# Patch embedding with the patches stationary in nine tiles, slots written out one by one, and quantised queries spread by GpSimd

## The edit

The image columns are laid out on the host as nine tiles of 128 patches (tile t holds patches 128t to 128t+127 of all images, 24 chunks of 128 rows of the contraction), and each chunk is one matmul with the 128 patches stationary and 192 weight columns moving. Bias is added by VectorE as it copies the sum out of PSUM. Tiles 0 and 1 are computed ahead of the slots; the 168 matmuls of tiles 2 to 8 lie in slots 0 to 23, eight per slot in the first six and seven in the others. The loop is gone: all slots are written out. Per-array semaphores at the start let the first matmuls run before all weights are in, and 14 matmuls on constants precede them. VectorE masks queries and keys of an image in one instruction (`ek`, 4 x 68 columns), GpSimd spreads the masked queries into `eqbd` itself, after the softmax subtraction, and the full scores are multiplied ahead of the masked ones.

```diff
+WARM = 14
...
-def build(nc, a_x, l_x, text_ids, w_shift_a, w_shift_l, w_mid_a, w_mid_l, tok_vec, tok_bias, vocab,
+PATCH_TILES = BATCH * NPATCH // P
+CHUNKS_K = 24
+CHUNK_ORDER = (0, 1, 2, 3, 4, 7, 8, 11, 12, 13, 14, 15, 5, 6, 9, 10, *range(16, CHUNKS_K))
+PLAIN_CHUNKS = 12
+SUMMED_CHUNKS = 16
+EMBED_AT = {}
+for _n in range((PATCH_TILES - 2) * CHUNKS_K):
+    EMBED_AT.setdefault(_n // 8 if _n < 48 else 6 + (_n - 48) // 7, []).append((2 + _n // CHUNKS_K, _n % CHUNKS_K))
+NORM_AT = {max(b for b, work in EMBED_AT.items() if (t, CHUNKS_K - 1) in work) + 1: t for t in range(2, PATCH_TILES)}
+NORM_AT[0] = 1
+LAST_EMBED = max(EMBED_AT)
...
+def pieces(t):
+
+    for b in range(t * P // NPATCH, ((t + 1) * P - 1) // NPATCH + 1):
+        lo, hi = max(t * P, b * NPATCH), min((t + 1) * P, (b + 1) * NPATCH)
+        yield b, lo - b * NPATCH, lo - t * P, hi - lo
...
-        ps_front, ps_vp, ps_eo = bank[4], bank[5], bank[7]
+        ps_front, ps_vp = bank[4], bank[5]
+        ps_eo = [bank[7][:, 0:D], bank[3][:, 0:D]]
...
         def slots_of(eng, slot):
 
-            for b in range(FIRST):
+            for b in range(BATCH + 1):
                 slot(b, b % 4)
-            with eng.Fori(FIRST, LAST, 4) as b:
-                for m in range(4):
-                    slot(b + m, m)
-            for b in range(LAST, BATCH + 1):
-                slot(b, b % 4)
...
-            def load_images(p):
-
-                sp.wait_ge(sem["emb_mm"], p)
-                sp.dma_start(xa[:], a_x[p] if is_static(p) else a_x[bass.ds(p, 1)].squeeze(0)).then_inc(sem["x_in"], 16)
-                sp.dma_start(xl[:], l_x[p] if is_static(p) else l_x[bass.ds(p, 1)].squeeze(0)).then_inc(sem["x_in"], 16)
-
-            load_images(0)
-            sp.dma_start(wa[:], w_shift_a).then_inc(sem["weights_in"], 16)
-            sp.dma_start(wl[:], w_shift_l).then_inc(sem["weights_in"], 16)
-            sp.dma_start(wma[:], w_mid_a).then_inc(sem["weights_in"], 16)
-            sp.dma_start(wml[:], w_mid_l).then_inc(sem["weights_in"], 16)
...
+            def load_patches(t, part):
+
+                if t >= 2:
+                    sp.wait_ge(sem["emb_mm"], t - 1)
+                if part == 0:
+                    sp.dma_start(xp[:, t % 2, 0:16], a_x[t]).then_inc(sem[f"xa_in{t % 2}"], 16)
+                else:
+                    sp.dma_start(xp[:, t % 2, 16:CHUNKS_K], l_x[t]).then_inc(sem[f"xl_in{t % 2}"], 16)
+
+            load_patches(0, 0)
+            sp.dma_start(wa[:], w_shift_a).then_inc(sem["wa_in"], 16)
+            sp.dma_start(wma[:], w_mid_a).then_inc(sem["wm_in"], 16)
+            sp.dma_start(wml[:], w_mid_l).then_inc(sem["wm_in"], 16)
+            sp.dma_start(wl[:], w_shift_l).then_inc(sem["wl_in"], 16)
+            load_patches(0, 1)
+            sp.dma_start(tok_row[:], tok_vec).then_inc(sem["tok_in"], 16)
+
+            def store_patches(t):
+                sp.wait_ge(sem["emb_done"], t + 1)
+                for b, row, at, n in pieces(t):
+                    sp.dma_start(h0[b * S + row:b * S + row + n, :], tok2[at:at + n, :]).then_inc(sem["emb_out"], 16)
...
                     load_h0(b + 3, 0)
+                if b in NORM_AT and b > 0:
+                    store_patches(NORM_AT[b])
...
+                if b == LAST:
+                    sp.wait_ge(sem["emb_mm"], PATCH_TILES)
...
+            def spread_quantised(b):
+
+                pool.wait_ge(sem["ek_done"], b + 1)
+                for g in range(2):
+                    last = nc.gpsimd.tensor_tensor(
+                        eqbd[:, g, 0:HH * S].rearrange("p (h s) -> p h s", h=HH), ek[:, g, :].unsqueeze(1).to_broadcast([HALF, HH, S]),
+                        head_mask[:].unsqueeze(2).to_broadcast([HALF, HH, S]), ALU.mult)
+                last.then_inc(sem["eqbd_done"], 1)
...
                 if runs(b, 0, BATCH - 2):
...
                     nc.gpsimd.tensor_tensor(sc2[:], sc1[:, 1 - par], smax[:].unsqueeze(2).to_broadcast([P, TILES, S]),
                                             ALU.subtract).then_inc(sem["shifted"], 1)
+                if runs(b, 0, BATCH - 2):
+                    spread_quantised(b + 1)
...
-                if par == 1 and runs(b, 0, BATCH - 5):
-                    embed_rstd(pair(b, m, 2))
-                    embed_affine(pair(b, m, 2))
+                if b in NORM_AT and b > 0:
+                    embed_rstd(NORM_AT[b])
+                    embed_affine(NORM_AT[b])
...
         @block.tensor
         def _(pe):
-            def embed(p, k):
-
+            def embed(t, k):
 
...
-                e = k // 2
-                half = ps_eo[0:HALF, e * 4 * NPATCH:(e + 1) * 4 * NPATCH]
-                for a in range(2 * (k % 2), 2 * (k % 2) + 2):
-                    for c in range(4):
-                        nc.tensor.matmul(half, wa[:, 4 * a + c, e * HALF:(e + 1) * HALF],
-                                         xa[:, :, a:a + 2 * GRID - 1:2, c:c + 2 * GRID - 1:2],
-                                         start=(a == 0 and c == 0), stop=False)
-                    for c in range(2):
-                        last = nc.tensor.matmul(half, wl[:, 2 * a + c, e * HALF:(e + 1) * HALF],
-                                                xl[:, :, a:a + 2 * GRID - 1:2, c:c + GRID],
-                                                start=False, stop=(a == 3 and c == 1))
-                if k == 3:
+                    pe.wait_ge(sem[f"xa_in{t % 2}"], 16 * (t // 2 + 1))
+                    if t >= 2:
+                        pe.wait_ge(sem["emb_copied"], t - 1)
+                if t == 0 and k == 0:
+                    pe.wait_ge(sem["wa_in"], 16)
+                if t == 0 and k == PLAIN_CHUNKS:
+                    pe.wait_ge(sem["w_sum"], 1)
+                if t == 0 and k == SUMMED_CHUNKS:
+                    pe.wait_ge(sem["w_sum"], 2)
+                if k == SUMMED_CHUNKS:
+                    pe.wait_ge(sem[f"xl_in{t % 2}"], 16 * (t // 2 + 1))
+                c = CHUNK_ORDER[k]
+                last = nc.tensor.matmul(ps_eo[t % 2], xp[:, t % 2, c, :], wa[:, c, :] if c < 16 else wl[:, c - 16, :],
+                                        start=(k == 0), stop=(k == CHUNKS_K - 1))
+                if k == CHUNKS_K - 1:
                     last.then_inc(sem["emb_mm"], 1)
-
-            def embed_turn(p, q, second):
-
-                pe.wait_ge(sem["emb_bias"], q + 1)
-                if runs(p, 1, BATCH):
-                    pe.wait_ge(sem["emb_copied"], p)
-                for e in range(2):
-                    last = nc.tensor.transpose(ps_vp[0:2 * NPATCH, D + e * HALF:D + (e + 1) * HALF],
-                                               tokT[:, e, second * 2 * NPATCH:(second + 1) * 2 * NPATCH], ident[0:HALF, 0:HALF])
-                last.then_inc(sem["emb_turned"], 1)
...
             def scores(b, par):
-                pe.wait_ge(sem["eqbd_done"], b + 1)
+                pe.wait_ge(sem["qbd_done"], b + 1)
                 if runs(b, 1, BATCH):
                     pe.wait_ge(sem["score_copied"], b)
-                for into, lhs in ((ps_pred, eqbd), (ps_true, qbd)):
+                for into, lhs in ((ps_true, qbd), (ps_pred, eqbd)):
+                    if lhs is eqbd:
+                        pe.wait_ge(sem["eqbd_done"], b + 1)
                     for g in range(2):
-                        rhs = ek[:, g, :] if lhs is eqbd else qk[:, par, 2 + g, :]
+                        rhs = ek[:, 2 + g, :] if lhs is eqbd else qk[:, par, 2 + g, :]
...
             pe.wait_ge(sem["consts"], 1)
-            pe.wait_ge(sem["w_sum"], 1)
-            for k in range(4):
+            pe.wait_ge(sem["zeroed"], 5)
+            for n in range(WARM):
+                nc.tensor.matmul(ps_spare[:], ones_b[:], zero[:, 0:256].bitcast(BF16), start=True, stop=True)
+            for k in range(CHUNKS_K):
                 embed(0, k)
-            pe.wait_ge(sem["biases_in"], 16 * 9)
+            for k in range(10):
+                embed(1, k)
+            pe.wait_ge(sem["biases_in"], 16 * 7)
...
+            for k in range(10, 16):
+                embed(1, k)
             scores(0, 0)
-            embed(1, 2)
+            for k in range(16, CHUNKS_K):
+                embed(1, k)
...
-                if par == 1 and runs(b, 0, BATCH - 5):
-                    embed_turn(pair(b, m, 2), quad(b, m, 1), m // 2)
-                if runs(b, 0, BATCH - 8):
-                    embed(quad(b, m, 1 if m == 0 else 2), (m + 3) % 4)
-                if is_static(b) and BATCH - 8 < b < BATCH:
+                for t, k in EMBED_AT.get(b, ()):
+                    embed(t, k)
+                if LAST_EMBED < b < BATCH:
                     keep_busy()
...
             def embed_norm(p):
 
+                dve.wait_ge(sem["emb_mm"], p + 1)
+                if p >= 1:
+                    dve.wait_ge(sem["emb_done"], p)
+                nc.vector.tensor_tensor(tok[:], ps_eo[p % 2], tok_row[:, 2, :], ALU.add).then_inc(sem["emb_copied"], 1)
                 dve.wait_ge(sem["emb_copied"], p + 1)
```

(119 more changed lines are left out.)

45 lines of the change are left out of this document (9 added, 36 removed).

## The computation

```python
# 32 images of 3 x 96 x 96: 36 patches of 16 x 16 each, and 32 text tokens: 68 rows of 192 per image
shifts = [(0, 0), (-8, -8), (-8, 8), (8, -8), (8, 8)]
tokens = concatenate([patchify(roll(x, s)) for s in shifts], -1)      # 36 x 3840 per image
h = layernorm(tokens @ W.T + b) * gamma + beta                        # 36 x 192
h = concatenate([h, txt_weight[x_txt]], 1)                            # 68 x 192
q, k, v = split(layernorm(h) @ qkv_w.T + qkv_b)                       # 12 heads of 16
pred = quant(q) @ quant(k).T        # quant: sign and power of two; picks 32 keys per query
attn = softmax(where(in top 32 of pred, q @ k.T / 4, nothing)) @ v
h = h + attn @ proj_w.T + proj_b
# then: two routers pick 4 of 128 matrices per token and stage, tokens are sent through them (FFN)
```

## Where the time went without the edit

| | before |
|---|---|
| median of 3 runs (range) | 1147.29 us (1137.06 to 1151.06) |
| profiled execution, its own time | 1142.62 us |
| span of its trace | 1140.8 us |
| PE busy, all of the span | 916.8 us (80%) |
| PEld busy | 755.9 us (66%) |
| DVE busy | 711.9 us (62%) |
| POOL busy | 513.7 us (45%) |
| ACT busy | 439.9 us (39%) |
| chain that ended last, by engine | PE 52%, issue 17%, DVE 13%, POOL 7%, DMA 4%, ACT 3% |

### One profiled run, no edit

How to read it: one execution, slowest core, us unless ns; L and a number is a source line. 1 busy time by engine, 2 the same in 40 slices (tenths; PEclk the granted TensorE clock), 3 DMA queues, 4 the chain that set the end, 5 groups by cost and what they waited for, 6 DMA issues and landing times.

```text
span 1140.8 us, 22926 instructions
## 1 busy us (share of the span) xinstructions
PE 916.8 (80%) x5919; PEld 755.9 (66%) x5919; DVE 711.9 (62%) x4400; ACT 439.9 (39%) x1370; POOL 513.7 (45%) x728
## 2 busy tenths in 40 slices
PE   3799999999999999876516899978878777769910
PEld 3788888888888876654305689967767434636810
DVE  1188999889989999946854689722424233325533
ACT  0133333333434443336302344422424455638810
POOL 4234554444544454245574610155444665464155
PEclk9798898979888898957557899978979899969965
DMA  6012323232333355113627555534876555458633
GB/s 206 27 36 103 124 99 125 110 124 101 134 114 139 104 177 181 32 27 92 161 73 244 180 157 141 152 116 134 300 285 250 188 188 180 172 186 275 231 111 97
DMA packets 81311, 167.60 MB, mean 147 GB/s; under 512 B 12944, under 2 KB 39376, under 8 KB 79536
## 3 DMA queue, kind: packets, MB, share of 16 engines
q1 hardware_dynamic: 55824, 111.18, 30.6%
q10 hardware_dynamic: 14112, 32.12, 7.4%
q0 software_dynamic: 11264, 23.09, 6.9%
HBM read 84.81 MB, written 81.53 MB: 146 GB/s over the span
## 4 chain that ended last, share of the span: by engine, by line
PE 52%; issue 17%; DVE 13%; POOL 7%; DMA 4%; ACT 3%; another core or an unknown queue 2%; SPq 1%; DVEq 0%; ACTq 0%; POOLq 0%
PE bank L1198 16%; PE bank L1243 10%; PE bank L940 5%; DVE work L1335 5%; PE bank L1186 4%; DVE top L1329 4%; PE bank L998 3%; POOL early L713 3%; PE bank L975 2%; PE bank L944 2%; PE bank L1234 2%; PE bank L1021 2%; PE bank L986 1%; ACT m_y L917 1%
## 5 line engine op out<-in xcount | busy, mean ns | idle before, releaser
L897 ACT ACTIVATE m_y<-bank 64x128 f32<-64x128 f32 x392 | 106.6, 272 | 198.9 <-PE bank L1198 159.9
L1198 PE MATMUL bank<-f_all,place 96*128 (+1 forms) x792 | 161.6, 352 | 22.9 <-issue 12.3
L1335 DVE MATCH_REPLACE8 work<-top,work 128x68 f32<-128x68 f32 x896 | 179.4, 212 | 0.0
L917 ACT ACTIVATE m_y<-bank 64x192 f32<-64x192 f32 x392 | 127.5, 325 | 81.8 <-issue 29.6
L1198 PEld LDWEIGHTS bank<-f_all,place 96*128 96x128 f32 x792 | 127.9, 208 | 36.6 <-issue 19.3
L1243 PE MATMUL bank<-r_all,place 128*128 (+1 forms) x396 | 122.0, 432 | 21.7 <-DVE place L1604 11.0
L1596 DVE COPY place<-bank 96x256 f32<-96x256 f32 x147 | 57.1, 417 | 128.9 <-PE bank L1186 75.9
L1329 DVE MAX8 top<-work 128x8 f32<-128x68 f32 x896 | 129.5, 214 | 5.9 <-ACT tru L777 2.7
L940 PE MATMUL bank<-xa,early 128*96 128x144 f32 x512 | 105.7, 362 | 20.9 <-DVE early L1356 19.0
L1604 DVE COPY place<-bank 128x128 f32<-128x128 f32 x147 | 38.4, 288 | 128.5 <-PE bank L1234 62.0
L720 POOL DMA_INDIRECT slots_g<-early,s_all x68 | 66.8, 982 | 106.4 <-DVE early L1624 89.4
(11 more groups left out here) (188 smaller groups left out, 1783.5 us busy)
## 6 DMA issues: line engine op xcount, KB each, us to landing
early<-slots_x SPq DMA_DIRECT2D x49, 384.0 KB
slots_y<-m_y ACTq DMA_DIRECT2D x49, 384.0 KB
slots_h<-m_y ACTq DMA_DIRECT2D x49, 256.0 KB
early<-slots_g SPq DMA_DIRECT2D x49, 256.0 KB
f_all<-in_f_know SPq DMA_DIRECT2D x16, 768.0 KB
r_all<-in_r_know SPq DMA_DIRECT2D x16, 768.0 KB
slots_x<-zero SPq DMA_DIRECT2D x28, 360.0 KB, 3.1
slots_x<-zero SPq DMA_DIRECT2D x28, 336.0 KB, 3.2
```

The lines of the kernel that those rows point to most:

```text
L897: last = nc.scalar.activation(m_yh[rows, d, t, :], bank[2 + t][rows, h * R:(h + 1) * R], ACT.Copy)
L917: last = nc.scalar.activation(m_y[rows, d, t, :], bank[2 + t][rows, h * D:(h + 1) * D], ACT.Copy)
L1198: last = nc.tensor.matmul(into, m_xT[t][0:HALF, c, :], matrix[:, ..., c * R:(c + 1) * R], start=(c == 0), stop=(c == 1))
L1335: last = nc.vector.match_replace(work[:, par, c, :], top8[:, c, :], work[:, par, c, :], TAKEN)
```

## Expected

TensorE and VectorE were taken as nearly full, so slots shrink until the fuller one stops them. Savings of 24 us (both engines), 8 us (loop) and 6 us (start) sum to 38 us: 1109 us, range 1082 to 1132.

## Measured

New time over old: 0.957, so faster.

The changed kernel takes 1100.18 us (median, 1086.16 to 1109.69) against 1149.17 us for the kernel before on the same chips: a ratio of 0.957, 95% interval 0.951 to 0.964. Ratios and intervals leave out executions over 1.5% longer than the fastest of the same kernel, so a ratio can differ from the quotient of two medians. The profiled execution took 1092.26 us, its span is 1090.4 us, 50.4 us less than that of before.

What follows compares the result with a forecast made beforehand.

Steps and rivals of the forecast that it cites:

- TensorE's saving: Per slot, the embedding falls from 4.56 to 3.95 us and the turning back goes: 0.8 us off 24 slots, 19 us.
- What bounds the slots: In the slots, TensorE and VectorE are nearly full; both get shorter, so slots shrink until the fuller stops them: 24 us.
- VectorE's saving: Per slot, masks and normalisations cost about 0.55 us less: 17 us over 31 slots, not added in full to TensorE's.
- The loop: Entering the loop shows 6.87 us of issue on the chain; with smaller pieces at each turn, 8 us saved.
- The start: First tile's embedding: half as many records, no turn, no ScalarE, fewer arrays awaited; 6 us saved.
- GpSimd's new work: Two more spreads of 867 ns per slot on GpSimd, busy 57.3 of 120 us, so there is room.
- The strongest rival: VectorE's next search waits 1.15 us for later masked scores in all 31 slots: 36 us lost, 1145 us; no separate chance.

## Review

### Why the prediction was right

The prediction was 1109 us, from a saving of 38 us; measured were 1100 us and 49 us. A slot is the stretch from the start of one image's top-32 search to the start of the next. The main cause of the gain is that both engines that filled the slots got less to do at once, TensorE most of all: slots 0 to 23 went from 13.52 to 12.25 us, 30.6 of the 50.4 us between the two traces. With TensorE's saving alone given back, by multiplying patches with zeros in the same slots, the slots took 13.32 us, and the kernel took 1134 us where the changed kernel is estimated at 1105 us on that chip (0.957 times the 1154 us of the kernel before).

- **What bounds the slots.** That TensorE and VectorE are both nearly full, so that the slot shrinks until the fuller one stops it, held. Starting from the old kernel with its loop written out (13.21 us per slot), letting GpSimd spread the masked queries gave 12.90 us, and the new patches on top of that 12.25 us. Cutting VectorE's work alone gave 0.31 us of its 0.56 where the embedding ran; in the slots behind it, one at a low clock left out, it gave 0.59 us. Now VectorE sets the plain slots: 11.26 of 11.4 us busy at the full clock. What the prediction did not have is the granted clock: with TensorE's saving given back, slots at a clock of 1.00 still took 11.5 to 12.4 us, and those at 0.86 to 0.88 took 12.5 to 13.8, where the changed kernel took 11.5 us at 0.85 (slots without a normalisation, all three). As these rows read, most of what TensorE's cut brings is room for the stretches at the lower clock.
- **TensorE's saving** was mis-sized, by half: 0.8 us per slot were taken off. The price of a record was taken from a matmul of other shape, 0.28 us; the embedding's own record costs 0.220 us, so 14 cost 3.1 us, and with the turns gone the saving is about 1.7 us per slot. It did not all come through, because VectorE stops the slot first. The prediction counted a smaller saving than there was and a larger share of it that arrives, 24 us of 19 + 17 for both engines; of about 41 + 17 us, 27.0 arrived. So it is partly luck that the sum came out close (27.0 is 30.6 us in slots 0 to 23 and 3.9 in slots 24 to 30, less the 7.5 that the loop written out gave alone). The Trainium skill, "Perfetto Trace Analysis", section "Identifying the Most-Contended Engine", says that the matmul busy share does not tell how near TensorE is to its limit. The traces agree in part: 98.9% before and 96.0% after between 240 and 360 us, while a slot's embedding became 1.7 us shorter; but at 99.7% (between 100 and 300 us, with the saving given back) it did set most of the slots.
- **VectorE's saving** was right: 0.55 us per slot forecast; 0.56 us from the masks, and over slots 0 to 15 its busy time per slot fell from 12.36 to 11.79 us.
- **The loop**: 8 us were forecast for writing it out, about right, but for a wrong reason, which is luck. The 6.87 us of "issue" on the chain was taken for the entry into the loop. The same step is in the kernel after, which has no loop:

```profile
104.48 5.01 issue
109.53 1.20 POOL sc L672
```

  It ends in GpSimd's addition of the masked scores, whose group on the page after shows what it waits for, ScalarE's step behind the search (90.6 us in 32 slots), not for the loop:

```profile
L672 POOL TENSOR_TENSOR sc<-work,tru 128x476 f32<-128x476 f32 x32 | 38.0, 1187 | 90.6 <-ACT work L827 90.6
```

  What the loop cost at its turns are slots of 15.0 to 15.5 us where others of the kind took 13.4; VectorE's wait there has no name in the trace of before (engine, line, releaser: us in total, times, longest, between 60 and 430 us) and is missing with the loop written out:

```profile
DVE h1b L1343 <- issue: 7.7, 4, 2.0
```

  Written out alone, the slots became 7.5 us shorter in sum, and the kernel 0.3 to 10 us (ratio 0.9912 to 0.9997). The four turns account for 3.8 us of the 7.5, since the slot after each turn had been shorter; 4.3 us lie in two other slots, of 16.7 and 14.4 us, that had a low granted clock before. Whether the turns brought those two about is not shown.
- **The start** was mis-sized most: 6 us forecast, 13.8 us measured. With the loop alone written out the first search started at 57.3 us instead of 60.0, so 11 us are the new start's. Before, 96 records of the first four images ran from 19.0 to 34.7 us and were followed by ScalarE's bias, the turn and a copy; now 48 records run from 10.3 to 19.1 us, and VectorE takes their sum straight from PSUM. Starting early was worth little: with all arrays awaited first, the first search came 2.9 us later. The other 8 us are put down to the shorter series; no run takes its parts one by one, or leaves out the 14 matmuls on constants.
- **GpSimd's new work**, for which it was said to have room, held: two spreads of 865 ns for the 867 forecast, and 70.7 of 120 us busy between 240 and 360 us. The Trainium skill, "GPSIMD Engine Reference", section "3.1 Elementwise — side-by-side cycle accounting", states about 2.6 cycles per element for such an operation with two inputs, 2.2 ns as an estimate with the page's clock of 1.2 GHz; the trace agrees, 865 ns for 408 elements, 2.1 ns each, in bf16 as in float32.
- **The strongest rival**, that the search would wait for the later masked scores in every slot, 36 us, did not happen: VectorE waited for copied scores 1.1 us in all between 60 and 430 us, and from the second search on GpSimd's spread ended 2.9 to 6.9 us ahead of it. VectorE's wait, in the same columns as above:

```profile
DVE top L1329 <- ACT tru L792: 1.1, 2, 0.9
```

What stays open is the price of the spread alone in the changed kernel: with VectorE masking the spread queries again the kernel took 1119 us in one execution and 1134 to 1140 us in three at a lower granted clock, and a run with TensorE's slack filled took 1122 us; whether the slack brings the lower clock was not settled. So TensorE's cut without VectorE's has no clear number either.

### What to carry to other kernels

When two engines each fill a repeating slot, price both: a cut on one comes through only down to the other's work. Here the cut on VectorE alone gave 0.31 us per slot, and both cuts together 0.96 us, from 13.21 us. To see what a cut was worth, give the saved work back alone and measure the slots again, at each granted clock apart. Measure slots by the distance between the same instruction in neighbouring slots: two traces of kernels with the same slots gave 12.25 and 12.26 us, where whole runs of one kernel scatter by 2%. A long "issue" on the chain is a wait without a name, so see whether it stands at the place that it is put down to before counting it.

### What the runs showed that was not expected

The granted clock decides single slots of the changed kernel: slot 24, from 340.2 to 356.9 us, took 16.7 us at 0.64, the slots after it 11.0 to 11.8 us at 0.85 to 1.00. It follows a slot in which TensorE was idle for 2.4 of 12.7 us (stretch, its length, then busy us and instructions of PE, PEld, DVE, ACT and POOL; granted clock, DMA share, GB/s):

```profile
327.50:340.20 12.70, 10.30 (x75) 8.26 (x73) 11.45 (x93) 4.06 (x11) 7.08 (x11) 0.67 0.37 137
340.20:356.90 16.70, 16.70 (x101) 12.22 (x100) 13.68 (x97) 5.20 (x14) 8.98 (x15) 0.64 0.09 31
356.90:368.70 11.80, 11.72 (x105) 8.82 (x103) 11.60 (x93) 5.71 (x16) 7.08 (x11) 1.00 0.83 266
```

The idle time has a cause in the program. Slot 23 holds one embedding matmul and not seven, as the description of the change has it, and the ten matmuls on constants that the program puts into slots without embedding begin in slot 24 only. TensorE's instructions (start, us, ..., idle before):

```profile
330.46 0.49 PE L954 MATMUL bank<-early,xp 128*128 128x192 f32 x2
333.35 0.46 PE L1031 MATMUL bank<-ident,o 68*96 68x68 f32 x2 [2.40 <-DVE o L1425]
333.60 1.49 PE L999 MATMUL bank<-qk,qbd 96*128 96x68 f32 x6
...
348.29 4.25 PE L1068 MATMUL bank<-zero,ones_b 128*128 128x512 bf16 x10
352.38 0.28 PE L1031 MATMUL bank<-ident,o 68*96 68x68 f32 x2
352.50 0.83 PE L999 MATMUL bank<-qk,qbd 96*128 96x68 f32 x6
```

Right behind the 2.40 us the six records of the scores take 1.49 us, and 0.83 us some nineteen us later. From 335 to 349 us the granted clock was 0.50, which is 1.2 GHz, with TensorE on record all the time; a mean between 0.50 and 1.00 is that of a stretch partly at 1.2 and partly at 2.4 GHz. VectorE's work in slot 24 was 13.7 us, so the slot was TensorE's. How much of the 3 us between them is the clock's is not told apart from the ten matmuls on constants, which took 4.25 us of it. The same slot took 16.2 to 16.7 us in the four other traces of kernels with the new patches; no run put more work into slot 23.
